# A routed cross-attention and FFN kernel: gaps in the weight buffers, the mixed tile's second expert in fp32, and matmuls on zeros in a pause of TensorE

### What does this kernel compute?

```
n1  = layernorm(x)                                   # 32 x 64 tokens, D = 256
att = softmax(where(mask, n1 @ ctx.T / 16, -1e30))   # 64 x 64 per batch
x   = x + where(any(mask), att @ ctx, 0)
n2  = layernorm(x)
top = argmax(softmax(n2 @ Wg.T))                     # expert 0 or 1
h0  = gelu(n2 @ W0a.T + b0a);  out0 = h0 @ W0b.T + b0b   # F = 512
h1  = relu(n2 @ W1a.T + b1a);  out1 = h1 @ W1b.T + b1b
x   = x + where(top == 0, out0, out1)
```

### Which lines change?

The weight buffers `wi_all` and `wi_sel` get 4 more floats behind each 256, which nothing uses. Unit 8 takes its weights in float32 straight from the inputs in DRAM, into the part of `ctx_t_sb` that the attention has finished with, and multiplies in fp32, one matmul for each product; its input and its hidden values are kept unsplit in the same memory. 26 matmuls on zeros are put ahead of `end_warm`.

```diff
     return next(A for A in ATT if A.end * P >= min(TOK, (s + 2) * GROUP))
+GAP = 4
 def xattn_ffn(nc, x, ctx, ctx_t, mask, gate_w, w_in, b_in, w_out, b_out, out):
...
         b_out_row = sb("b_out_row", [1, E, D])
         wi = sb("wi", [P, KC, E * F])
-        wi_all = sb("wi_all", [P, E, 2, 2, KC, GROUP], F32R)
-        wi_sel = sb("wi_sel", [P, WI_BUFS, 2, 2, KC, GROUP], F32R)
+        wi_all = sb("wi_all", [P, E, 2, 2, KC, GROUP + GAP], F32R)[:, :, :, :, :, 0:GROUP]
+        wi_sel = sb("wi_sel", [P, WI_BUFS, 2, 2, KC, GROUP + GAP], F32R)[:, :, :, :, :, 0:GROUP]
         bias_sel = sb("bias_sel", [P, WI_BUFS, 2 * EC + D])
...
         curve = xc[:, :, :].rearrange("p (q c) n -> p q c n", q=2)
         out_sb = wo[:, 0:2 * TILES].rearrange("p (s t) d -> p s t d", s=2)
+        wo_last = ctx_t_sb[:, 0:2].rearrange("p g k (h d) -> p (g k h) d", d=D)
+        wi_last = ctx_t_sb[:, 2:4]
+        x2t_last = ctx_t_sb[:, 4, :, 0:P]
+        hid_last = ctx_t_sb[:, 5].rearrange("p q (c n) -> p q c n", c=2)
         part = wo[:, 2 * TILES:2 * TILES + 1]
...
         def hid_ps(u, q):
             return ps_hid[q][:, :].rearrange("p (c n) -> p c n", c=2)[:, :, toks_of(u)]
-        def hid_of(u, q, low):
-            if u == UNITS - 1:
-                return (x2t_lo if low else x2t_hi)[:, 0, :, q * P:(q + 1) * P]
+        def hid_of(q, low):
             return (hid_lo if low else hid_hi)[:, q]
...
                     sp.wait_ge(y_set, u - WI_BUFS + 1)
                 b = u % WI_BUFS
+                if u == UNITS - 1:
+                    sp.wait_ge(scores_done, len(ATT))
                 for q in range(2):
-                    sp.dma_start(wi_sel[:, b:b + 1, q].bitcast(F32), wi_all[:, bass.ds(expert_of[u], 1), q].bitcast(F32)
-                                 ).then_inc(wi_chosen[b][q], 16)
+                    if u == UNITS - 1:
+                        sp.dma_start(wi_last[:, q].unsqueeze(1),
+                                     w_in.rearrange("p k (e q f) -> p e q k f", e=E, q=2)[:, bass.ds(expert_of[u], 1), q]
+                                     ).then_inc(wi_last_loaded[q], 16)
+                    else:
+                        sp.dma_start(wi_sel[:, b:b + 1, q].bitcast(F32),
+                                     wi_all[:, bass.ds(expert_of[u], 1), q].bitcast(F32)).then_inc(wi_chosen[b][q], 16)
                     if q == 0:
                         sp.dma_start(bias_sel[:, b:b + 1], act_bias[:, bass.ds(expert_of[u], 1)]
                                      ).then_inc(bias_chosen[b], 16)
+                if u == UNITS - 1:
+                    sp.dma_start(wo_last[:, :, :].unsqueeze(1),
+                                 w_out.rearrange("p (e c) d -> p e c d", e=E)[:, bass.ds(expert_of[u], 1)]
+                                 ).then_inc(wo_last_loaded, 16)
             load_x(0)
...
                     act.wait_ge(first_done, 2 * (s - 1))
                 act.copy(x2t_hi[:, s % 2], ps_turn[:, :]).then_inc(x2t_hi_done, 1)
+            def keep_last():
+                act.wait_ge(scores_done, len(ATT))
+                act.wait_ge(x2_turned, SLOTS)
+                act.copy(x2t_last[:, :, :], ps_turn[:, :].rearrange("p (k n) -> p k n", k=KC)[:, :, P:]
+                         ).then_inc(x2t_last_done, 1)
             def bend(u, q):
...
                 n = 2 * u + q
                 act.wait_ge(hid_done, n + 1)
-                if 0 < u < UNITS - 1:
+                if u:
                     act.wait_ge(second_done, n - 1)
-                act.copy(hid_of(u, q, 0), hid_ps(u, q)).then_inc(hid_hi_done, 1)
+                act.copy(hid_of(q, 0), hid_ps(u, q)).then_inc(hid_hi_done, 1)
             def wi_hi(e):
...
             set_y(5)
             bend(5, 1)
+            keep_last()
             keep_x2t(7)
...
             set_y(8)
             bend(8, 0)
-            keep_hi(8, 0)
             bend(8, 1)
-            keep_hi(8, 1)
         @block.vector
...
                 n = 2 * u + q
                 dve.wait_ge(curve_done, n + 1)
+                if n == 2 * UNITS - 2:
+                    dve.wait_ge(scores_done, len(ATT))
                 for c in range(2):
                     k = EC + 2 * q + c
-                    last = dve.scalar_tensor_tensor(out=hid_ps(u, q)[:, c], in0=hid_ps(u, q)[:, c],
+                    dst = hid_last[:, q, c] if u == UNITS - 1 else hid_ps(u, q)[:, c]
+                    last = dve.scalar_tensor_tensor(out=dst, in0=hid_ps(u, q)[:, c],
                                                     scalar=bias_sel[:, u % WI_BUFS, k:k + 1],
...
                 n = 2 * u + q
                 dve.wait_ge(hid_hi_done, n + 1)
-                if 0 < u < UNITS - 1:
+                if u:
                     dve.wait_ge(second_done, n - 1)
-                dve.tensor_tensor(hid_of(u, q, 1), hid_ps(u, q), hid_of(u, q, 0).bitcast(F32), ALU.subtract
+                dve.tensor_tensor(hid_of(q, 1), hid_ps(u, q), hid_of(q, 0).bitcast(F32), ALU.subtract
                                   ).then_inc(hid_lo_done, 1)
...
             hidden_low(7, 1)
             merge(8, 0)
-            hidden_low(8, 0)
             merge(8, 1)
             take_first()
-            hidden_low(8, 1)
             take_second()
...
             def first_product(u, q):
                 n, s = 2 * u + q, min(u, SLOTS - 1)
-                pe.wait_ge(wi_chosen[u % WI_BUFS][q], 16 * (u // WI_BUFS + 1))
+                if u < UNITS - 1:
+                    pe.wait_ge(wi_chosen[u % WI_BUFS][q], 16 * (u // WI_BUFS + 1))
                 if u:
                     pe.wait_ge(hid_lo_done, n - 1)
+                if u == UNITS - 1:
+                    pe.wait_ge(wi_last_loaded[q], 16)
+                    pe.wait_ge(x2t_last_done, 1)
+                    for c in range(2):
+                        for k in range(KC):
+                            w = wi_last[:, q, k, c * P:(c + 1) * P]
+                            last = pe.matmul(hid_ps(u, q)[:, c], w, x2t_last[:, k], start=(c == 0 and k == 0),
+                                             stop=(k == KC - 1), skip_group_check=True)
+                    last.then_inc(first_done, 1)
+                    return
                 pe.wait_ge(x2t_hi_done, s + 1)
...
                 if q == 0:
                     pe.wait_ge(y_set, u + 1)
+                if u == UNITS - 1:
+                    pe.wait_ge(wo_last_loaded, 16)
+                    pe.wait_ge(hid_done, n + 1)
+                    for c in range(2):
+                        last = pe.matmul(y_of(u, 1), hid_last[:, q, c], wo_last[:, 2 * q + c, :], start=False,
+                                         stop=(q == 1 and c == 1), skip_group_check=True)
+                    last.then_inc(second_done, 1)
+                    return
                 pe.wait_ge(hid_hi_done, n + 1)
...
                     for t in tiles_of(u):
                         toks = slice((t - tiles_of(u)[0]) * P, (t - tiles_of(u)[0] + 1) * P)
-                        pe.matmul(y_of(u, t), hid_of(u, q, 0)[:, c, toks], weight(0, c), start=False, stop=False,
+                        pe.matmul(y_of(u, t), hid_of(q, 0)[:, c, toks], weight(0, c), start=False, stop=False,
                                   skip_group_check=True)
-                        pe.matmul(y_of(u, t), hid_of(u, q, 0)[:, c, toks], weight(1, c), start=False, stop=False,
+                        pe.matmul(y_of(u, t), hid_of(q, 0)[:, c, toks], weight(1, c), start=False, stop=False,
                                   skip_group_check=True)
...
                     for t in tiles_of(u):
                         toks = slice((t - tiles_of(u)[0]) * P, (t - tiles_of(u)[0] + 1) * P)
-                        last = pe.matmul(y_of(u, t), hid_of(u, q, 1)[:, c, toks], weight(0, c), start=False,
+                        last = pe.matmul(y_of(u, t), hid_of(q, 1)[:, c, toks], weight(0, c), start=False,
                                          stop=(q == 1 and c == 1), skip_group_check=True)
...
             first_product(0, 1)
             turn_probs(ATT[5])
+            keep_warm(26)
             end_warm()
```

More of the change, by code:

```diff
@@ L157, in xattn_ffn @@
         bias_chosen = [sem(f"bias_chosen{i}") for i in range(WI_BUFS)]
+        wi_last_loaded = [sem(f"wi_last_loaded{q}") for q in range(2)]
+        wo_last_loaded = sem("wo_last_loaded")
         stored = [sem(f"stored{i}") for i in range(2)]
@@ L215, in xattn_ffn @@
         x2t_lo_done = sem("x2t_lo_done")
+        x2t_last_done = sem("x2t_last_done")
         first_done = sem("first_done")
```

### Where does the old version spend its time?

How to read it: one execution, slowest core, us unless ns; L and a number is a source line. 1 busy time by engine, 2 the same in 40 slices (tenths; PEclk the granted TensorE clock), 3 DMA queues, 4 the chain that set the end, 5 groups by cost and what they waited for, 6 DMA issues and landing times.

```text
span 99.6 us, 2744 instructions
## 1 busy us (share of the span) xinstructions
PE 85.7 (86%) x867; PEld 76.5 (77%) x867; DVE 73.6 (74%) x236; ACT 68.7 (69%) x186; POOL 56.5 (57%) x79
## 2 busy tenths in 40 slices
PE   3999877898778895599999999999999999999900
PEld 3976546637547785379998999999999999999800
DVE  5365986999999899987878759559596687573710
ACT  2377899989999999925976855657857466635200
POOL 3970615388838879775047788158976061733150
PEclk9999999999999999958999999999999999999995
DMA  0999999999598229879449995599999961112011
GB/s 29 323 299 329 436 380 413 397 379 381 216 381 274 67 66 366 314 185 399 172 111 328 423 393 184 165 322 359 383 406 366 376 266 64 53 59 105 0 53 53
DMA packets 12593, 25.58 MB, mean 257 GB/s; under 512 B 1698, under 2 KB 6946, under 8 KB 12324
## 3 DMA queue, kind: packets, MB, share of 16 engines
q1 hardware_dynamic: 10994, 21.18, 58.7%
q0 software_dynamic: 1536, 4.23, 11.8%
q10 hardware_dynamic: 50, 0.00, 0.0%
HBM read 10.53 MB, written 4.23 MB: 148 GB/s over the span
## 4 chain that ended last, share of the span: by engine, by line
PE 49%; ACT 17%; DMA 9%; DVE 9%; SPq 7%; issue 4%; POOLq 1%; POOL 1%; ACTq 0%
DMA x_sb<-x 9%; PE ps_hid L1185 8%; PE ps_hid L1187 7%; PE ps_hid L1191 7%; PE ps_y L1214 7%; PE ps_y L1216 7%; PE ps_y L1222 7%; ACT probs L545 4%; ACT square L558 3%; PE ps_turn L1165 3%; ACT xc L587 3%; DVE wi_all L832 2%; DVE stats L762 2%; SPq L307 2%; SPq L301 2%
## 5 line engine op out<-in xcount | busy, mean ns | idle before, releaser
L454 POOL DMA_INDIRECT out<-wo,slot_rows x16 | 15.5, 971 | 14.2 <-DVE wo L878 7.9
L860 DVE SCALAR_TENSOR_TENSOR ps_hid<-ps_hid,bias_sel,xc 128x256 f32<-128x256 f32 (+1 forms) x36 | 15.2, 472 | 7.0 <-ACT xc L587 6.8
L439 POOL DMA_INDIRECT routed<-rows,place x16 | 17.2, 1073 | 5.7 <-issue 4.0
L587 ACT ACTIVATE xc<-ps_hid,bias_sel 128x256 f32<-128x256 f32 (+1 forms) x36 | 14.5, 459 | 7.9 <-PE ps_hid L1191 7.9
L1185 PE MATMUL ps_hid<-x2t_hi,wi_sel 128*128 128x256 f32 (+1 forms) x72 | 19.0, 296 | 0.0
L1187 PE MATMUL ps_hid<-x2t_hi,wi_sel 128*128 128x256 f32 (+1 forms) x72 | 18.3, 287 | 0.0
L1214 PE MATMUL ps_y<-wo_all,hid_hi 128*128 x64 | 16.0, 283 | 0.0
L1216 PE MATMUL ps_y<-wo_all,hid_hi 128*128 x64 | 15.7, 280 | 0.0
L1185 PEld LDWEIGHTS ps_hid<-x2t_hi,wi_sel 128*128 128x128 f32 x72 | 14.1, 196 | 0.7 <-issue 0.7
L1187 PEld LDWEIGHTS ps_hid<-x2t_hi,wi_sel 128*128 128x128 f32 x72 | 14.1, 196 | 0.0
L871 DVE TENSOR_TENSOR hid_lo<-ps_hid,hid_hi 128x512 fp32r<-128x512 f32 x16 | 11.0, 689 | 4.2 <-ACT hid_hi L596 4.0
(11 more groups left out here) (98 smaller groups left out, 176.4 us busy)
## 6 DMA issues: line engine op xcount, KB each, us to landing
wi_sel<-wi_all SPq DMA_DIRECT2D x18, 512.0 KB, 4.5
x_sb<-x SPq DMA_DIRECT2D x8, 256.0 KB, 7.3
ctx_t_sb<-ctx_t SPq DMA_DIRECT2D x8, 256.0 KB, 7.3
ctx_sb<-ctx SPq DMA_DIRECT2D x8, 256.0 KB, 8.6
slot_rows<-routed SPq DMA_DIRECT2D x7, 260.0 KB, 2.8
bias_sel<-act_bias SPq DMA_DIRECT2D x9, 132.0 KB, 4.6
wi<-w_in SPq DMA_DIRECT2D x1, 1024.0 KB, 7.7
wo<-w_out SPq DMA_DIRECT2D x1, 1024.0 KB, 11.1
```

What stands on the lines that cost most here:

```text
L439: pool.indirect_dma_start(routed, bass.IndirectOffsetOnAxis(ap=place[:, t:t + 1], axis=0), rows[:, t], None).then_inc(scattered[A.a], 16)
L454: pool.indirect_dma_start(out, bass.IndirectOffsetOnAxis(ap=ids, axis=0), out_sb[:, s % 2, t], None).then_inc(stored[s % 2], 16)
L587: last = act.activation(curve[:, q, c, toks_of(u)], hid_ps(u, q)[:, c], ACT.Gelu, bias=bias_sel[:, u % WI_BUFS, 2 * q + c:2 * q + c + 1])
L860: last = dve.scalar_tensor_tensor(out=hid_ps(u, q)[:, c], in0=hid_ps(u, q)[:, c], scalar=bias_sel[:, u % WI_BUFS, k:k + 1], in1=curve[:, q ...
```

### How fast was the old version?

| what | before |
|---|---|
| time, median of 3 runs | 101.88 us |
| the profiled execution, time | 101.35 us |
| the profiled execution, span | 99.6 us |
| TensorE busy (matmul) | 85.7 us, 86% |
| VectorE busy | 73.6 us, 74% |
| ScalarE busy | 68.7 us, 69% |
| GpSimd busy | 56.5 us, 57% |
| DMA packets | 12,593, 25.58 MB |
| share of TensorE in the chain that ended last | 49% |

### What was predicted before the run?

The prediction took TensorE to bound the kernel from 41.6 us on. It summed 101.9 - 0.6 (the pause) - 1.0 (the last unit) = 100.3 us, with a range of 98.8 to 101.7.

### What happened to the run time?

Run time went up by 3.2%.

The changed kernel takes 104.09 us (median of 4 runs, 103.81 to 104.41), the kernel before on the same chip 101.52 us (4 runs): a ratio of 1.032, 95% interval 1.026 to 1.037. It is slower. Ratios here leave disturbed runs out and medians do not, so the two can differ; the program's single runs scatter by 1 to 2 us.

The account below looks back on a forecast made before the run.

Parts of the forecast that it names:

- The gap: Weight copies: each 4 KB run becomes four of 1 KB; counted as nothing alone, but could let the clock's gain through.
- the strongest way to the other side: Four times the weight packets: rows and weights late at two or three units, 103.5 us; slower by over 2%: 0.07.
- The pause: TensorE's 1.84 us idle before 40.65, filled by 26 matmuls on zeros: up to 1.35 us free, 0.6 us counted.
- The last unit: End of kernel: fp32 products, 2.8 to 3.6 us together, without the two steps behind each merge; 1.0 us gained.

### Why was the prediction wrong?

**The main cause.** The kernel's second half starts slot 5 when that slot's rows have been scattered to DRAM and read back, and in the kernel before they arrived just as TensorE was ready for them (transposes at 66.08 us, without a wait). In the changed kernel that scatter took 5.81 us to land in place of 3.48, slot 5 began 2.76 us later, after a wait of 1.87 us, and the end came 2.95 us later. Most of that wait is one notice: the load waits for 64 of them, 63 were in at 63.05 us, and the last came alone at 64.75. Two parts of the change are under suspicion. The gap by itself gave a ratio of 1.015 (0.999 to 1.031), with 1 KB packets that moved the weights at 356 GB/s, not 399, ahead of that scatter, and a last notice that came 1.52 us behind the rest. The 26 matmuls on zeros by themselves made the kernel 0.9% slower (0.2% to 1.5%), with a last notice 1.67 us behind the rest. In the changed kernel without the gap and with 26 matmuls on zeros fewer at the start, which brings its program back in length, the scatter took 3.55 us, but the times (100.37 to 104.56 us) scatter too much to tell what that gives back.

**The gap, of which the prediction said "I count nothing for it alone, but it could let the clock's gain through."** This step failed, and the hope in it had the wrong sign. Smaller packets did not let rows through sooner; each 1,024 bytes took 46 ns where a quarter of a 4,096-byte packet took 40, and the copies drained later. The prediction had named this as the strongest way to the other side, with 103.5 us, and gave slower by over 2% a chance of 0.07. Copying the gap along with the weights, in runs of 4,160 bytes, gave the rate back (402 GB/s), and a gap of 64 bytes did not (373), so the length of the runs sets the rate and not their place. With the gap taken out of the change the ratio fell from 1.032 to 1.017 (1.001 to 1.032).

**The pause, of which up to 1.35 us were to come free and 0.6 to reach the end.** The first half held: the clock from 43 to 46 us rose from 0.55 to 1.00. The second failed. TensorE gave everything back in a wait of 1.22 us ahead of slot 3, a wait that the prediction had seen coming; slot 3 even began 0.61 us later than before, as the last notice of its rows' scatter came 1.13 us behind the others. A cost of the added matmuls themselves was not in the sum. What it consists of is shown in part. With the 26 put at the program's start and the pause left empty the last scatter still took 5.63 us; with 26 taken away at the start and the pause filled it took 3.42 us. So in these traces it isn't the earlier TensorE that makes that scatter late. In four traces, all with more matmuls on zeros, a packet of the last scatter starts as a 16 KB packet of an instruction queue ends (to within 0.02 us), about 1 us after the rest. In the changed kernel itself the first late packet starts 1.03 us after the end of those instructions, with weights in between, so there the link is an inference. The Trainium skill says in "Runtime: NRT & Kernel Launch", section "Instruction fetch mechanics", that an engine's instruction memory is refilled in blocks of 16 KiB while it runs and that the cost is mostly hidden. The size agrees with the trace (7 packets, 0.11 MB), and TensorE before was busy for 3.00 of the 3.00 us around such a packet (60.5 to 63.5 us); for a scatter behind one it was not hidden. That one late notice is enough agrees with the Trainium skill's "DMA: Bandwidth & Descriptors", section "Why a DMA increments its semaphore by 16 and not by 1": the engines finish independently, and only the full count means that all data has landed.

**The last unit, from which 1.0 us was to be gained.** This held nearly. From its first matmul to the last sum it took 97.78 - 92.59 = 5.19 us in place of 6.16. Alone it made the kernel 0.6% faster (0.2% to 1.0%). Its matmuls took 1.95 + 1.89 = 3.84 us, above the 2.8 to 3.6 estimated. The estimate had read the readout's row "x16" as 16 matmuls; the program has 8 there, and the trace lists each fp32 matmul twice (x16 for the last unit's eight). That 0.47 us for a whole 256-column one came near the estimated 0.35 to 0.45 is therefore partly luck.

**What stays open.** The trace doesn't say on which of the 16 engines a packet ran, nor whose instructions a 16 KB packet holds; both are read from the times. What makes such a packet meet a scatter is open. That the longer program moves it there isn't shown: with the pause filled and the program no longer, one ran from 61.58 to 62.96 us, 11 packets of the last scatter started meanwhile, and none was late, while the scatter before it had a late notice and TensorE waited 1.01 us for slot 3; and the gap alone, without a longer program, had one too. Nor is it shown how often it happens: each kernel has one trace, and the twelve runs with the zeros alone spread from 101.2 to 104.3 us. No run moved such a packet without moving a matmul. The 1.16 us that TensorE lost behind slot 5 weren't taken apart.

### What carries over to other kernels?

Where rows arrive just as an engine is ready for them, the trace shows no wait, yet an engine that gets there earlier gains nothing, and rows that come later cost in full; find such places before counting a gain ahead of them. Keep copies in long runs where DMA engines are full, and copy a few unused bytes rather than cut a run. When a harmless addition costs time far from where it stands, look at each notice of the transfer that came late, and lay the instruction queue's packets beside it: one notice of 64 can be the whole delay.

### What did the runs show of the hardware?

- 1,024-byte packets between SBUF buffers took 46 ns (median), 4,096-byte ones 159 ns: 356 to 373 GB/s with the engines full (three kernels with a gap between runs) in place of 399 to 402. The section "Specifications" of the Trainium skill's page "DMA: Bandwidth & Descriptors" gives 512 bytes as enough for the full rate; these runs differ, and the measurement decides.
- Late packets of a scatter start as a 16 KB packet of instructions ends, which took about 1 us: a scatter packet starts at 4.57 us after the first packet of its block where the instructions end at 4.59, and so in three more traces (4.71 and 4.72, 4.59 and 4.61, 5.34 and 5.36). It isn't so each time: in one trace 11 scatter packets start during such a packet and none is late.
- A load that waits for 64 notices waited for one of them: in six kernels the last came 1.2 to 1.8 us behind the one ahead of it, before the change 0.34 us.
- The four 256-column fp32 matmuls of the last product took 1.89 us, 0.47 us each, the eight 128-column ones 1.95 us, 0.24 us each; the trace lists each of them twice (x8 and x16).
